# Decay matrices from four 32-row matmuls inside the C projection, with the router and the routing moved ahead of the gate

## The edit

The cumulative sums of all 16 columns come from one small matmul whose stationary operand is the steps spread to rows 0 to 3 of each group of 32 rows. VectorE copies them masked into `blk`, and four matmuls with 32 rows each, into banks 4 to 7, spread every row's sum over all partitions. ScalarE then adds the position's own sum as a bias with Relu, writes the exponentials, and also takes `e0` from the same banks. The array that GpSimd built and the triangular matmuls are gone. The step sums stand behind the B and X projection, the four spreads between the two halves of the C projection, the router's matmuls behind its second half and in bank 3. On VectorE `dt_out` stands before `v_gen`, `route` before `silu`, and `place` before `chunks`. ScalarE copies B and X block 1 before it waits for VectorE's steps. The outputs of two chunks are ordered pair by pair. The declarations of tiles and semaphores are left out below.

```diff
@@ -360,6 +364,8 @@
             for m in (ident, m_gt, m_le, m_lt, ones):
                 pool.memset(m[:, :], 0.0 if m is ident else 1.0)
             pool.memset(diag[:, :], 1.0)
+            pool.memset(block4[:, :], 0.0)
+            pool.memset(dtx[:, :, :], 0.0)
             pool.iota(number[:, :], pattern=[[1, 1]], base=0, channel_multiplier=1,
                       allow_small_or_imprecise_dtypes=True)
             pool.memset(macc[:, :], 0.0)
@@ -377,6 +383,9 @@
             step.link(pool.affine_select(out=diag[:, :], in_=diag[:, :], compare_op=ALU.is_ge, fill=0.0,
                                          base=0, pattern=[[-HEADS, J]], channel_multiplier=1))
+            for r in range(4):
+                step.link(pool.affine_select(out=block4[:, :], in_=block4[:, :], compare_op=ALU.not_equal, fill=1.0,
+                                             base=-32 * r, pattern=[[-1, 4]], channel_multiplier=1))
             pool.affine_select(out=diag[:, :], in_=diag[:, :], compare_op=ALU.is_gt, fill=0.0,
                                base=HEADS, pattern=[[HEADS, J]], channel_multiplier=-1).then_inc(k_const, 1)
@@ -413,13 +422,6 @@
                 last.then_inc(w_ready, 1)
                 pool.wait_ge(w_ready, g + 1)
-            def dt_tri(g):
-                pool.wait_ge(dt_ready, g + 1)
-                if not (isinstance(g, int) and g == 0):
-                    pool.wait_ge(y_done, 2 * g)
-                pool.tensor_tensor(rd[:, :, :], m_le[:, :].unsqueeze(1).broadcast_to([P, NCK, P]),
-                                   dr[:, 3, :].unsqueeze(2).broadcast_to([P, NCK, P]), ALU.mult).then_inc(rd_ready, 1)
-
             def causal(g):
                 for k in range(4):
                     wait_alone(pool, e_ready, 4 * g + k + 1, waited_pool)
@@ -441,7 +443,6 @@
             def iteration(g, first=False, last=False):
                 if not last:
                     front(g + 1)
-                dt_tri(g)
                 causal(g)
                 if not first:
                     scatter(g - 1)
@@ -506,22 +507,47 @@
                 ms = Steps(act, ma_step, 1)
                 ms.start(g)
                 copy_bx(g, 0)
-
+                copy_bx(g, 1)
                 act.wait_ge(dtin_ready, g + 1)
                 ms.link(act.activation(dr[:, 2, :], dr[:, 1, :], ACT.Exp))
                 act.activation(dr[:, 2, :], dr[:, 2, :], ACT.Ln, bias=1.0).then_inc(sp_ready, 1)
                 ms.end()
-                for k in range(1, 4):
-                    copy_bx(g, k)
-                for b in range(2):
+                copy_bx(g, 2)
+                copy_bx(g, 3)
+                if tail:
+                    copy_x2(g - 1)
+                act.wait_ge(csj_ready, g + 1)
+                act.activation(dcy[:, :], bank[0][:, P:P + NCK], ACT.Exp, scale=-1.0).then_inc(decay_ready, 1)
+
+                def copy_c(b):
                     act.wait_ge(c_done, 2 * g + b + 1)
                     for par in range(2):
                         last = act.activation(ct_hd[:, :, 4 * b:4 * b + 4, par],
                                               bank[1 + b][64 * par:64 * par + 64, :].rearrange("p (q t) -> p t q", q=4), ACT.Copy)
                     last.then_inc(c_copied, 1)
+
+                def decay(r):
+                    act.wait_ge(d_done, 4 * g + r + 1)
+                    for c in range(4):
+                        last = act.activation(rd[:, 4 * r + c, :], bank[4 + r][:, P * c:P * c + P], ACT.Relu,
+                                              bias=csj[:, 4 * r + c:4 * r + c + 1])
+                    last.then_inc(gap_ready, 1)
+                    act.activation(e0[:, 2 * r:2 * r + 2, :],
+                                   bank[4 + r][0:DS, :].rearrange("p (c hh i) -> p c hh i", c=2, hh=2)[:, :, 1, :],
+                                   ACT.Exp, scale=-1.0).then_inc(e0_ready, 1)
+                    act.wait_ge(gap_ready, 4 * g + r + 1)
+                    act.activation(rd[:, 4 * r:4 * r + 4, :], rd[:, 4 * r:4 * r + 4, :], ACT.Exp, scale=-1.0).then_inc(e_ready, 1)
+
+                copy_c(0)
+                if not (isinstance(g, int) and g == 0):
+                    act.wait_ge(y_done, 2 * g)
+                decay(0)
+                decay(1)
+                copy_c(1)
                 if tail:
-                    act.wait_ge(x2T_done, g)
-                    act.activation(x2T[:, :, :], bank[3][:, :].rearrange("p (k t) -> p k t", k=KT), ACT.Copy).then_inc(x2T_ready, 1)
+                    router_exp(g - 1)
+                decay(2)
+                decay(3)
                 ss = Steps(act, silu_step, 4)
                 ss.start(g)
                 for b in range(2):
@@ -533,22 +559,17 @@
                     act.activation(part, part, ACT.Exp, scale=-1.0).then_inc(sigmoid_ready, 1)
                 ss.end()
                 if tail:
-                    tail_a(g - 1)
-                act.wait_ge(sigma_done, g + 1)
-                act.activation(dcy[:, :], bank[0][:, 0:NCK], ACT.Exp, scale=-1.0).then_inc(decay_ready, 1)
-                act.wait_ge(e0_done, g + 1)
-                for b in range(2):
-                    last = act.activation(e0[:, 4 * b:4 * b + 4, :], bank[7][DS * b:DS * b + DS, :].rearrange("p (c i) -> p c i", c=4),
-                                          ACT.Exp, scale=-1.0)
-                last.then_inc(e0_ready, 1)
-                for k in range(4):
-                    act.wait_ge(d_done, 4 * g + k + 1)
-                    act.activation(rd[:, 4 * k:4 * k + 4, :], bank[4 + k % 2][:, :].rearrange("p (c i) -> p c i", c=4),
-                                   ACT.Exp, scale=-1.0).then_inc(e_ready, 1)
-
-            def tail_a(g):
+                    square_up(g - 1)
+
+            def copy_x2(g):
+                act.wait_ge(x2T_done, g + 1)
+                act.activation(x2T[:, :, :], bank[3][:, :].rearrange("p (k t) -> p k t", k=KT), ACT.Copy).then_inc(x2T_ready, 1)
+
+            def router_exp(g):
                 act.wait_ge(lsum_ready, g + 1)
                 act.activation(s_rt[:, 1, :], s_rt[:, 0, :], ACT.Exp, scale=-1.0).then_inc(rexp2_ready, 1)
+
+            def square_up(g):
                 act.wait_ge(up_done, g + 1)
                 ts = Steps(act, ta_step, 1)
                 ts.start(g)
@@ -579,9 +600,9 @@
             with act.Fori(1, NT - 1) as g:
                 iteration(g)
             iteration(NT - 1, last=True)
-            act.wait_ge(x2T_done, NT)
-            act.activation(x2T[:, :, :], bank[3][:, :].rearrange("p (k t) -> p k t", k=KT), ACT.Copy).then_inc(x2T_ready, 1)
-            tail_a(NT - 1)
+            copy_x2(NT - 1)
+            router_exp(NT - 1)
+            square_up(NT - 1)
             def copy_x(tile):
@@ -750,7 +771,13 @@
             def dt_out(g):
                 dve.wait_ge(sp_ready, g + 1)
-                stt(dr[:, 3, :], dr[:, 0, :], 0.0, dr[:, 2, :], ALU.max, ALU.add).then_inc(dt_ready, 1)
+                stt(dr[:, 3, :], dr[:, 0, :], 0.0, dr[:, 2, :], ALU.max, ALU.add)
+                stt(dtx[:, :, 0:4], dr[:, 0, :].rearrange("p (r c) -> p r c", c=4), 0.0,
+                    dr[:, 2, :].rearrange("p (r c) -> p r c", c=4), ALU.max, ALU.add).then_inc(dt_ready, 1)
+                dve.wait_ge(cs_done, g + 1)
+                tt(blk[:, :, :], bank[0][:, 0:P].unsqueeze(1).broadcast_to([P, 4, P]),
+                   block4[:, :].unsqueeze(2).broadcast_to([P, 4, P]), ALU.mult).then_inc(blk_ready, 1)
+                ts_(csj[:, :], bank[0][:, P + NCK:P + 2 * NCK], -1.0, None, ALU.mult).then_inc(csj_ready, 1)
             def silu(g):
                 for b in range(2):
@@ -780,7 +807,7 @@
                         positions(2 * half + k)
                     for k in range(2):
                         decayed(2 * half + k)
-                dve.wait_ge(e0_ready, g + 1)
+                dve.wait_ge(e0_ready, 4 * g + 4)
                 tt(ct_ck[:, :, 1, :], ct_ck[:, :, 1, :], e0[:, :, :], ALU.mult).then_inc(cts_ready, 1)
             def gate_y(g):
@@ -814,7 +841,7 @@
                 K = rs_.link
                 s = s_rt[:, 2, :]
                 dve.wait_ge(logits_done, g + 1)
-                tt(s_rt[:, 0, :], bank[0][:, 0:EXP], brow[:, :], ALU.add).then_inc(lsum_ready, 1)
+                tt(s_rt[:, 0, :], bank[3][:, 0:EXP], brow[:, :], ALU.add).then_inc(lsum_ready, 1)
                 dve.wait_ge(rexp2_ready, g + 1)
                 K(ts_(s_rt[:, 1, :], s_rt[:, 1, :], 1.0, None, ALU.add))
                 K(dve.reciprocal(s, s_rt[:, 1, :]))
@@ -862,7 +889,7 @@
                 rs_.start(g)
                 dve.wait_ge(rank_done, g + 1)
                 rs_.link(tt(oh[:, 1, :, :], oh[:, 0, :, :],
-                            bank[7][:, 0:EXP].unsqueeze(1).broadcast_to([P, TOPK, EXP]), ALU.mult))
+                            bank[0][:, 0:EXP].unsqueeze(1).broadcast_to([P, TOPK, EXP]), ALU.mult))
                 rs_.link(dve.tensor_reduce(posf[:, 0:TOPK], oh[:, 1, :, :], AX.X, ALU.add))
```

(100 more changed lines are left out.)

## The computation

```python
dt = softplus(params[..., 0]); a = exp(-dt)            # 16 heads per token
cs = cumsum(log(a).reshape(nb, nc, 64))                # chunks of 64 positions
L = where(tri, exp(cs[..., :, None] - cs[..., None, :]), 0.0)
scores = einsum('znid,znjd->znij', Cc, Bc) * L
y_diag = einsum('znij,znjh->znih', scores, Xc)
states = einsum('znj,znjd,znjh->zndh', exp(cs[..., -1:] - cs), Bc, Xc)
y_inter = einsum('znid,zndh,zni->znih', Cc, S_prev, exp(cs))
out = (y_diag + y_inter) * silu(res) @ w_out.T         # then residual and layer norm
s = sigmoid(xf @ Wr.T + br)                            # router: 8 groups of 4 experts,
idx, w = top 6 of the experts of the best 4 groups     # then shared and routed experts
```

## Where the time went without the edit

| | us |
|---|---|
| time, median of three runs | 1843.82 (1840.12 to 1846.09) |
| profiled execution, its own time | 1838.58 |
| its span in the profile | 1836.9 |
| PE busy, share of the span | 1531.3, 83% |
| DVE busy | 883.6, 48% |
| ACT busy | 451.4, 25% |
| POOL busy | 510.6, 28% |
| one turn, first w_dt matmul group to the next (619.06 to 687.89) | 68.8 |

### Its profile

One profiled execution on the slowest core, in us unless ns is written; L12 is line 12 of the kernel. 1 busy time (PEld: TensorE's weight loads), 2 busy tenths in 40 slices (PEclk: granted clock), 3 DMA queues, 4 the chain that ended last, 5 costly groups with the idle time before them and its releaser, 6 DMA issues.

```text
span 1836.9 us, 35178 instructions
## 1 busy us (share of the span) xinstructions
PE 1531.3 (83%) x11154; PEld 1225.3 (67%) x11155; DVE 883.6 (48%) x2407; ACT 451.4 (25%) x1152; POOL 510.6 (28%) x545
## 2 busy tenths in 40 slices
PE   0699999999999999999999999788999899895000
PEld 0669778778778778778778779566677666664000
DVE  8544555655655655645645743522222222222675
ACT  0123123123123123123123133033334333332000
POOL 3331423423413423413413421200000000001775
PEclk9989999999999999999999999889999999998555
DMA  9200110110110110110110100435455656554886
GB/s 385 92 2 2 42 40 1 41 40 1 41 40 1 41 40 1 41 40 1 41 40 1 40 35 6 172 115 189 166 171 194 201 188 207 181 188 154 241 248 185
DMA packets 68731, 177.22 MB, mean 96 GB/s; under 512 B 10720, under 2 KB 12896, under 8 KB 63840
## 3 DMA queue, kind: packets, MB, share of 16 engines
q1 hardware_dynamic: 49312, 97.17, 15.3%
q0 software_dynamic: 19392, 79.71, 13.1%
HBM read 106.58 MB, written 70.25 MB: 96 GB/s over the span
## 4 chain that ended last, share of the span: by engine, by line
PE 54%; DVE 12%; issue 9%; DMA 8%; SPq 8%; POOL 5%; ACT 3%; DVEq 0%; POOLq 0%; ACTq 0%
PE bank L1039 18%; PE bank L1187 6%; DMA expert_results<-w_bx 5%; PE bank L1130 3%; PE bank L1088 3%; PE bank L1148 3%; DMA w_bx<-expert_rows 3%; PE bank L1260 3%; PE bank L1171 3%; PE bank L1169 3%; POOL w_bx L472 3%; PE bank L1267 3%; DVE rs L727 2%; PE bank L1025 2%; DVE var L725 2%
## 5 line engine op out<-in xcount | busy, mean ns | idle before, releaser
L1039 PE MATMUL bank<-xT,w_bx 128*128 128x128 f32 x2048 | 243.8, 282 | 31.8 <-ACT bx L502 31.8
L1039 PEld LDWEIGHTS bank<-xT,w_bx 128*128 128x128 f32 x2048 | 240.1, 198 | 34.2 <-ACT bx L502 34.2
L958 DVE COPY w_bx<-bank 128x512 f32 x108 | 74.7, 692 | 337.6 <-PE bank L1267 289.0
L433 POOL DMA_INDIRECT expert_rows<-xn,slot_now x96 | 93.0, 969 | 271.9 <-DVE macc L871 247.5
L759 DVE TENSOR_TENSOR gt<-gt,bank 128x512 f32<-128x512 f32 x32 | 22.0, 688 | 275.9 <-ACT gt L533 275.9
L1260 PEld LDWEIGHTS bank<-xT,w_bx 128*128 128x128 f32 x928 | 113.7, 195 | 47.6 <-issue 46.5
L427 POOL TENSOR_SCALAR_AFFINE_SELECT rd<-rd 128x512 f32<-128x512 f32 x64 | 41.7, 657 | 324.3 <-ACT rd L546 324.3
L1260 PE MATMUL bank<-xT,w_bx 128*128 128x128 f32 x928 | 116.8, 280 | 14.3 <-issue 13.5
L596 ACT ACTIVATE us<-bank 128x128 f32<-128x128 f32 x216 | 59.9, 277 | 276.3 <-PE bank L1260 276.3
L1260 PEld LDWEIGHTS bank<-xT,w_o 128*128 128x128 f32 x800 | 95.9, 192 | 39.5 <-issue 39.5
L1025 PE MATMUL bank<-ident,xn 128*128 128x128 f32 x564 | 88.3, 281 | 38.8 <-DVE xn L729 18.8
(11 more groups left out here) (255 smaller groups left out, 2619.3 us busy)
## 6 DMA issues: line engine op xcount, KB each, us to landing
w_bx<-expert_rows SPq DMA_DIRECT2D x112, 256.0 KB, 2.7
expert_results<-w_bx SPq DMA_DIRECT2D x108, 256.0 KB, 2.0
w_bx<-in_experts POOLq DMA_DIRECT2D x14, 1024.0 KB, 6.1
w_o<-in_experts POOLq DMA_DIRECT2D x14, 1024.0 KB, 5.7
expert_rows<-x2T SPq DMA_DIRECT2D x32, 256.0 KB, 2.7
w_bx<-in_w_bx SPq DMA_DIRECT2D x1, 4096.0 KB, 13.8
h_and_shared<-h SPq DMA_DIRECT2D x16, 256.0 KB, 2.5
w_c<-in_w_c SPq DMA_DIRECT2D x1, 2048.0 KB, 18.2
```

Source lines behind the costliest of these rows:

```text
L433: pool.indirect_dma_start(out=lists, out_offset=bass.IndirectOffsetOnAxis(ap=slot_now[:, k:k + 1], axis=0), in_=xn2[:, :], in_offset=None) ...
L958: dve.tensor_copy(y_ring[:, slot_of(tile)], bank[3][:, :]).then_inc(y_ready, 1)
L1039: mm = pe.matmul(dst[:, P * m:P * m + P], w[:, k, cols + P * m:cols + P * m + P], xT[:, k, :], start=(k == 0), stop=(k == KT - 1))
```

## Forecast, written ahead of the run

TensorE, nine tenths busy, was taken to bound the 68.8 us turns over the tiles. 3.7 + 2.4 + 1.3 - 0.8 = 6.6 us a turn, over 14 to 15 turns about 94 us, gave 1750 us, range 1715 to 1792.

## Measured

The kernel now needs 6.1% less time.

The changed kernel takes 1732.17 us (median of four runs, 1725.96 to 1735.55) against 1844.02 us (median of four as well); the ratio is 0.9392, 95% interval 0.9359 to 0.9425. The profiled execution spans 1728.5 us against 1836.9.

A forecast was written before the change was run, and what follows sets the result against it.

The forecast's parts named there:

- e0: Part of the decays in TensorE's stream of a turn: its sums cost 1.08 us of the old 5.12 us.
- Main cause: Turns over the tiles, TensorE nine tenths busy: a turn shortens by what leaves TensorE's stream or waits, 6.6 us.
- The decays: TensorE's stream: 5.12 us of old matmuls become about 1.4 us, four row groups overlapping; 3.7 us less a turn.
- The wait: Before the fourth B and X block: 2.41 us goes because ScalarE's copy no longer stands behind VectorE's steps.
- Place out of the chain: Before the output projection VectorE ends last; removing place gives 1.3 us at most, quicker TensorE outputs nothing beyond.
- Front beside the first norm: Earlier scatter brings GpSimd's front next to the first layer norm, slowing VectorE there; 0.8 us a turn taken off.
- ScalarE's small operations: In the slow case, ScalarE's many small Relus delay the gate by another us.
- slow case: Four spreads run serially (saving 0.7 us), front costs 5 us before output projection, Relus delay the gate another us; 1855 us.

## Review

### Why the prediction was right, and where its steps were not

The forecast was 1750 us, 6.6 us a turn; the kernel took 1732 us, 7.4 us a turn (69.49 to 62.06 us, mean of the last 13 turns).

**Main cause, as forecast in kind: TensorE's own stream and its waits in the turn over the tiles became shorter.** From the first turn's start to the last one's the kernel is 107.0 us shorter, of 108.4 us between the two spans. Of the 7.4 us a turn, 3.5 come from the new decays, 3.3 from the wait in the B and X projection that is gone, and 1.3 from the stretch before the output projection. Other moves cost 0.7 us. A turn is explained like this:

| term, us a turn | forecast | measured |
|---|---|---|
| decays: four 32-row matmuls and the small sums for e0 and triangular products | 3.7 | 5.20 - 1.66 = 3.54 |
| the wait in the B and X projection | 2.4 | 3.33 |
| place out of the chain before the output projection | 1.3 | 1.32 |
| front of GpSimd beside the first norm | -0.8 | -0.04, inside the 1.32 |
| ranks moved ahead of the next tile's rows, C projection in two halves | none | -0.46 and -0.27 |
| sum | 6.6 | 7.46 (turns: 7.43) |

The first term is read from start to start in both traces; the old decays were not put back by themselves. The 3.33 were measured in the kernel before, with ScalarE's copy of block 1 alone moved ahead (66.16 us a turn against 69.49). The 1.32 is the distance from the turning (transposition) of the new rows to the output projection, 10.83 us before (669.99 to 680.82) and 9.51 us after (608.50 to 618.01). The ranks (two small matmuls that count a token's place in its experts' lists) took 0.37 us inside this distance before and now run outside it, 661.42 to 661.88, so that moving them changes a turn by 0.1 us only; the two halves of the C projection take 3.75 + 3.67 us from start to start, and 7.15 us in one piece.

**The decays: right.** The prediction took 5.12 us for the old matmuls and about 1.4 us for the new ones, with the small sums; they were 5.20 and 1.66 us. Four 32-row matmuls into four banks take 1.07 us together. Reading all 128 rows each, they took 3.44 us, and the turn was 2.17 us longer; so the overlap of the row groups is real, and TensorE's stream sets the turn there. The Trainium skill, page "TensorE: Matmul & The Clock Gate", section "Measured speedup vs the span model", gives 3.07 times for four row tiles of 32 rows and 512 columns; the 3.2 times measured here are close to it. The C projection pays something for it: with the 32-row matmuls between its halves these take 7.42 us, with the 128-row ones 7.22, in one piece 7.15. With these 0.20 us counted the factor is 2.7.

**The wait: right that it goes, wrong why, and too small.** The prediction said that it went because ScalarE's copy of block 1 no longer stood behind VectorE's steps. With that copy put back alone the changed kernel took 1734.7 us, the same, with the same turn of 62.06 us. The order on VectorE had already removed the wait: place (VectorE's six short operations that turn the ranks into slots) ahead of the chunks lets GpSimd scatter some 13 us earlier, counted from the start of the next turn. Its front no longer runs beside the second norm, and the steps come 6.4 us into a turn and not 13.2. Only with both place and the copy put back was the wait there again (1804.3 us, against 1771.0 with place alone put back). By the turns the wait cost 2.05 us a turn there (66.93 against 64.88), less than in the kernel before: the output projection, 8.76 us with place alone put back, took 7.26 us in 10 of the last 13 turns, so the loss by the clock in part moved from one wait to the other. On the other hand the early copy is enough by itself in the kernel before: it alone gave 1799.4 us, ratio 0.981. Each of the two is sufficient, so the gain must not be counted twice, nor given to one of them.

**The size of the wait: the clock was left out.** Behind the wait of 2.4 us TensorE's granted clock fell in 5 of the last 13 turns (0.72 over 6 us in the one read, where 1.00 is the 2.4 GHz level), and 32 matmuls took 5.47 us instead of 3.84. What decides in which turns it falls stays open. The turns of the kernel before are therefore 68.8 or 70.4 us long; the prediction read one turn of 68.8 us and took it for all. The profile's slices of 46 us hide this: a digit of 9 stands for 0.90 and more, and of the slices up to the last turn only the third, within the first turn, reads 8. Taking the wait away gave 3.33 us a turn, not 2.4.

**Place out of the chain: right size, one reason wrong.** The prediction held that VectorE ended last there and that quicker outputs on TensorE gave nothing beyond. In truth both engines arrived together: VectorE's gate ended at 680.74, and TensorE's stream ran without a gap into the projection at 680.82:

```profile
669.99 0.66 PE L1025 MATMUL bank<-ident,xT 128*128 128x128 f32 x4
...
677.71 2.84 PE L1148 MATMUL bank<-w_s,us 128*128 128x512 f32 x6
680.39 0.60 PE L1025 MATMUL bank<-ident,xn 128*128 128x128 f32 x4
```

With the outputs in their old order the changed kernel took 1748.2 us and 0.78 us more a turn, without any wait before the projection. The distance from the turning of the new rows to the projection shows that the 1.3 us needed both edits: it is 10.83 us before and 9.51 us after, but 10.80 us with place alone put back, and 10.39 us with the old outputs alone (5.8 us of outputs and not 3.8), where the ranks, moved out of this distance, explain 0.37 of the 0.44 us gained. Putting place back (VectorE runs it between the first norm and the gate again) cost more than its own 1.30 us of waiting: behind the longer wait (2.27 us, not 0.97) the output projection ran partly at the lower clock (granted 0.81, not 1.00), 8.59 us instead of 7.10, and the kernel took 1771.0 us.

**Front beside the first norm: the price did not come.** The prediction took off 0.8 us because GpSimd's front would slow this norm. The norm takes 4.84 us against 4.80. The distances read from the turn before were right (front's light operations begin at 611.91, its long ones at 614.24, the norm ends at 614.58), and the 0.8 us were too cautious. Beside the long operations VectorE does suffer, with place put back: a small operation with two SBUF inputs took 1.52 us instead of 0.22, while a small one with a single tensor input kept its 0.15. The Trainium skill, page "SBUF — State Buffer", section "SBUF: two separate sides", says that such a VectorE operation and a GpSimd one take turns on one shared port pair, each for a whole instruction; these two rows agree. The number of inputs does not tell all, however: the operation that writes the normalized rows, 512 columns from one tensor and two scalars, took 1.78 us instead of 0.55.

**ScalarE's small operations: no delay.** ScalarE's extra work (16 Relus of 128 columns a turn, 59 us more in all) lay off the path: no row of TensorE waits for a decay.

One sum of the prediction does not come out: the terms of its slow case (0.7 + 2.4 + 1.3 - 5 - 1 = -1.6 us a turn) give about 1867 us, not 1855. The forecast does not rest on it.

### What to carry to other kernels

When a wait goes, ask which of the edits removed it, and put each back alone; two edits can each suffice, and the cheap one (here ScalarE's copy moved by a line, 1.9% of the time) can be had without the rest. When two engines reach a point within 0.1 us of each other, a shorter chain on one of them gives nothing until the other is shortened too. Read several turns, not one, before a wait is priced: a wait on TensorE may cost a stretch of lower clock behind it.

### What the runs showed that I had not expected

- Waits of TensorE of 2.3 to 2.4 us were followed by a lower granted clock, in the last 13 turns every time with place alone put back (0.81 over 8.59 us) and five times in the kernel before (0.72 over 6 us), for 1.5 to 1.6 us of extra time. Behind the waits of 0.97 us the projection took 7.26 us each time (granted clock 1.00 where it was read), and from the second on the turns were equal within 0.1 us.
- A projection of 64 matmuls took 0.27 us longer in two halves around the four 32-row matmuls (7.42 us against 7.15). The split alone is little of it: around four 128-row matmuls the halves took 7.22 us.
- The stretch behind the tiles, untouched by all this, differed by up to 11 us between the profiles of kernels with the same routing (731 to 742 us from the last step projection to the end). So the comparison by turns is sharper than that by whole times.
